# Block-sparse attention in a fused transformer layer: the selection, diagonal and band masks as VectorE minima on the exponentials, with the mask rows brought through DRAM

**Profile.** How to read it: one execution, slowest core, us unless ns; L and a number is a source line. 1 busy time by engine, 2 the same in 40 slices (tenths; PEclk the granted TensorE clock), 3 DMA queues, 4 the chain that set the end, 5 groups by cost and what they waited for, 6 DMA issues and landing times.

```text
span 2518.6 us, 43449 instructions; the slowest of 8 cores (2508.2 to 2518.6 us)
## 1 busy us (share of the span) xinstructions
PE 2381.6 (95%) x17616; PEld 1325.1 (53%) x17616; DVE 603.0 (24%) x1366; ACT 525.9 (21%) x888; POOL 138.0 (5%) x261
## 2 busy tenths in 40 slices
PE   2468999999999999999999999999999999999999
PEld 2345776676777666644444444444444444444444
DVE  5624333343433334326300000001100000000000
ACT  4402333333333343335200000000000000000000
POOL 1011000000001000100000000000000000000000
PEclk9978999999999999999999999999999999999999
DMA  9977445545444531492443444434343439545520
GB/s 232 237 137 126 82 88 94 101 85 105 90 86 87 109 75 48 97 232 87 84 84 70 82 75 76 81 70 84 69 82 71 80 73 172 122 102 122 114 66 34
DMA packets 60144, 252.57 MB, mean 100 GB/s; under 512 B 7728, under 2 KB 8240, under 8 KB 45616
## 3 DMA queue, kind: packets, MB, share of 16 engines
q0 software_dynamic: 37008, 184.76, 41.5%
q1 hardware_dynamic: 22944, 65.03, 7.9%
HBM read 405.15 MB, written 16.78 MB: 168 GB/s over the span
## 4 chain that ended last, share of the span: by engine, by line
PE 84%; DMA 9%; DVE 4%; issue 1%; ACT 1%; SPq 0%; DVEq 0%; ACTq 0%; POOL 0%; POOLq 0%
PE PS L928 35%; PE PS L944 18%; PE PS L627 10%; PE PS L641 7%; DMA ARENA<-ARENA 4%; PE PS L721 4%; DMA ARENA<-xtok 3%; PE PS L814 2%; PE PS L853 2%; PE PS L822 2%; DMA ARENA<-wmod 2%; PE PS L699 1%; DVE ARENA L1153 1%; PE PS L774 1%; DVE ARENA L1144 1%
## 5 line engine op out<-in xcount | busy, mean ns | idle before, releaser
L928 PE MATMUL PS<-ARENA 128*128 128x512 bf16 x4096 | 886.1, 379 | 3.5 <-DVE ARENA L1347 3.5
L928 PEld LDWEIGHTS PS<-ARENA 128*128 128x128 bf16 x4096 | 401.1, 98 | 488.3 <-issue 6.5
L944 PE MATMUL PS<-ARENA 128*128 128x512 bf16 x2048 | 442.2, 379 | 0.0
L627 PE MATMUL PS<-ARENA 128*128 128x512 bf16 x1440 | 345.7, 381 | 0.0
L944 PEld LDWEIGHTS PS<-ARENA 128*128 128x128 bf16 x2048 | 200.4, 98 | 241.6
L1022 ACT ACTIVATE ARENA<-PS 128x512 bf16<-128x512 f32 x352 | 210.5, 598 | 465.9 <-PE PS L822 310.2
L1347 DVE TENSOR_TENSOR ARENA<-ARENA,PS 128x512 bf16<-128x512 bf16 x128 | 87.9, 688 | 775.7 <-ACT ARENA L1072 775.7
L641 PE MATMUL PS<-ARENA 128*128 128x128 bf16 x4096 | 257.1, 220 | 0.0
L1072 ACT ACTIVATE ARENA<-PS 128x512 bf16<-128x512 f32 x128 | 76.4, 598 | 784.1 <-PE PS L928 783.7
L641 PEld LDWEIGHTS PS<-ARENA 128*128 128x128 bf16 x4096 | 238.3, 98 | 2.8 <-issue 0.6
L627 PEld LDWEIGHTS PS<-ARENA 128*128 128x128 bf16 x1440 | 132.9, 98 | 129.3 <-issue 3.1
(11 more groups left out here) (106 smaller groups left out, 1264.2 us busy)
## 6 DMA issues: line engine op xcount, KB each, us to landing
ARENA<-wu POOLq DMA_DIRECT2D x64, 1024.0 KB, 7.8
ARENA<-wmod POOLq DMA_DIRECT2D x96, 512.0 KB, 12.1
ARENA<-wl POOLq DMA_DIRECT2D x32, 1024.0 KB, 9.1
ARENA<-wqkv POOLq DMA_DIRECT2D x48, 512.0 KB, 9.6
ARENA<-xtok SPq DMA_DIRECT2D x16, 1024.0 KB, 18.0
ARENA<-ARENA SPq DMA_DIRECT2D x96, 128.0 KB, 3.2
ARENA<-wo POOLq DMA_DIRECT2D x16, 512.0 KB, 21.4
ARENA<-xoT SPq DMA_DIRECT2D x16, 512.0 KB, 12.6
```

The source lines that it names most:

```text
L627: mm = e.matmul(bank(F_BANK[t]), wqkv_sb[:, n % 2, part, dc, :], hT[:, dc, i * 512:(i + 1) * 512], start=(dc == 0), stop=(dc == NDC - 1))
L928: mm = e.matmul(bank(2 * ((k + 2) % 4) + proj), wu_sb[:, hc % 4, proj, dc, :], h2[:, hf, dc, :], start=(dc == 0), stop=(dc == NDC - 1))
L944: mm = e.matmul(bank((2 * dc + hf + 4) % 8), wl_sb[u % 8][:, hl, :], act_at(part * 32 + hl)[:, hf * 512:(hf + 1) * 512], start=(part == 0 ...
```

**Old kernel.**

- time, median of 3 runs: 2524.61 us (2522.39 to 2526.63)
- profiled execution: its own time; span of its slowest core: 2520.1 us; 2518.6 us
- spans of the eight cores: 2508.2 to 2518.6 us
- TensorE matmuls, busy: 2381.6 us (95%)
- VectorE / ScalarE / GpSimd, busy: 603.0 (24%) / 525.9 (21%) / 138.0 us (5%)
- chain that ended last: TensorE 84%, DMA 9%, VectorE 4%

**Computes.**

```python
k_cmp = k.reshape(b, nb, 64, H, HD).mean(axis=2)
s_cmp = einsum('bnhd,bmhd->bhnm', q, k_cmp) * scale
p_cmp = softmax(where(cmp_mask, s_cmp, -1e30))
imp = p_cmp + 2.0 * cur_blk                      # the query's own block always counts
sel = top_k(imp, 8)[1]                           # 8 of 32 blocks of 64 keys, for each query and head
blk_sel = one_hot(sel, nb).sum(-2) > 0
slc_mask = blk_sel[..., idx // 64] & causal
s_full = einsum('bnhd,bmhd->bhnm', q, k) * scale
o_slc = einsum(softmax(where(slc_mask, s_full, -1e30)), v)
swa_mask = causal & (idx[:, None] - idx[None, :] <= 64)
o_swa = einsum(softmax(where(swa_mask, s_full, -1e30)), v)
o = o_cmp * g_cmp + o_slc * g_slc + o_swa * g_swa
```

**Patch.**

- The W slots go away: a head has 18 slots, and TensorE multiplies only K by Q in them.
- ScalarE writes the unmasked exponentials into one of eight buffers. For the ten slots of a head that hold the band, VectorE writes `min(P, band)` of their blocks to a buffer of its own (`PW`), in the six that hold a diagonal it takes the minimum with a triangle in place, and for all 18 slots it takes `min(P, M)` in place (`select`). A table entry is 2^127 where a value is kept and 0 where it is dropped.
- The selection rows (now 2^127 for a selected block) are stored from `T_sb` to DRAM, two stores for each head with SyncE waiting for each. From there each row of a mask, one key block of 64 keys, is loaded to 64 partitions at once: two DMAs for each segment of a slot, 48 for each head, into eight mask buffers. They share SyncE's queue with the swaps.
- The products with V are made some slots later than before (`PV_AT`).
- Around it: the modulation tiles are taken over 12 heads instead of 13 and use two other buffers, two instead of four tiles of the output weights are loaded early, and one wait ahead of a load of the feed-forward network is gone.

```diff
-KEYOFF = -32768.0
+KEEP = 2.0 ** 127
...
-    c["swam"] = np.concatenate([first, gen], 1).astype(BF)
-    c["tri"] = (KEYOFF * (tk > tq).astype(np.float32)).astype(BF)
+    c["swam"] = (KEEP * np.concatenate([first, gen], 1)).astype(BF)
+    c["tri"] = (KEEP * (tk <= tq).astype(np.float32)).astype(BF)
...
 def _slots():
     out = []
     for g in range(2):
-        for wi in range(2):
-            segs = []
-            for a in range(2):
-                jl = 2 * wi + a
-                segs.append((4 * g + jl, jl * 128, 128, a * 256))
-                segs.append((8 + 4 * g + jl, jl * 128, 128, a * 256 + 128))
-            out.append(("W", g, segs))
         c0 = 4 * g
         for o in (0, 8):
-            out.append(("D", g, [(o + c0, 0, 512, 0)]))
+            out.append((g, [(o + c0, 0, 512, 0)]))
         for o in (0, 8):
-            out.append(("D", g, [(o + c0 + 1, 128, 384, 0), (o + c0 + 3, 384, 128, 384)]))
-        out.append(("D", g, [(c0 + 2, 256, 256, 0), (8 + c0 + 2, 256, 256, 256)]))
+            out.append((g, [(o + c0 + 1, 128, 384, 0), (o + c0 + 3, 384, 128, 384)]))
+        out.append((g, [(c0 + 2, 256, 256, 0), (8 + c0 + 2, 256, 256, 256)]))
...
+BAND = {5 * g + k: [(jl, a, 8 * a + jl) for jl, a in b]
+        for g in range(2) for k, b in enumerate([[(0, 0)], [(0, 1)], [(1, 0), (3, 0)],
+                                                 [(1, 1), (3, 1)], [(2, 0), (2, 1)]])}
+BSEQ = {p: k for k, p in enumerate(sorted(BAND))}
+TRI_SEQ = {p: k for k, p in enumerate(p for p in sorted(BAND) if BAND[p][0][1] == 0)}
+
+PV_AT = {3: [("W", 0), ("W", 1)], 4: [("W", 2), ("W", 3)], 5: [("W", 4), ("D", 0), ("D", 1)],
+         6: [("D", 2), ("D", 3)], 7: [("D", 4)],
+         9: [("W", 5), ("W", 6)], 10: [("W", 7), ("W", 8), ("W", 9)],
+         11: [("D", 5), ("D", 6)], 12: [("D", 7), ("D", 8)], 13: [("D", 9), ("D", 10)],
+         14: [("D", 11), ("D", 12)], 15: [("D", 13)], 16: [("D", 14)], 17: [("D", 15)],
+         18: [("D", 16)], 19: [("D", 17)]}
+G_END = {0: 7, 1: 19}
+MASK_AT = {}
+for _p in range(NSL):
+    MASK_AT.setdefault((2, 3, 4, 4, 5, 6, 7, 8)[_p] if _p < 8 else _p, []).append(_p)
+NP, NM = 8, 8
...
-LATE_SLOTS = 6
+LATE_SLOTS = 5
...
+    if h < 12:
+        at[3] = [("MG", h, 0)]
+        at[9] = [("MG", h, 1)]
     if h >= 1:
         at[5] = [("OT", h - 1, 1)]
     if n < H:
-        at[16] = [("SC", n, 0)]
-        at[20] = [("T", n, 0)]
-        at[21] = [("T", n, 1)]
+        at[14] = [("SC", n, 0)]
+        at[17] = [("T", n, 0), ("T", n, 1)]
...
-MG_OF = [("MG", c // 5, 0 if c % 5 < 3 else 1) for c in range(64)]
+MG_OF = [("MG", c * 24 // 64 // 2, c * 24 // 64 % 2) for c in range(64)]
...
-MOD_SLOT = [i % 8 for i in range(32)] + [i % 4 for i in range(64)]
+MOD_SLOT = [i % 8 for i in range(32)] + [(0, 1, 8, 9)[i % 4] for i in range(64)]
...
+    sel_dr = nc.dram_tensor("sel_dr", [2, 32, OT], BF16, kind="Internal").ap()
...
-    P_sb = V_(B + 57472, [128, 4, 512], BF16)
+    P_sb = [V_(B + 57472 + 1024 * i if i < 4 else DD + 4096 + 1024 * i, [128, 512], BF16)
+            for i in range(NP)]
...
+    M_sb = V_(DD + 24576, [128, NM, 512], BF16)
...
+    WO_OFF = [DD + 16384, DD + 20480, A, A + 4096] + [A + 4096 * dc for dc in range(4, NDC)]
+    wo_sb = [V_(o, [128, NDC, 128], BF16) for o in WO_OFF]
...
+        def swap(p):
+            h, i = p // 3, p % 3
+            second = ("Q", h, 1) if i == 0 else ("K", h, 2 * i - 1)
+            e.wait_ge(f_evA, ACT_NO[second])
+            if p >= 2:
+                e.wait_ge(rope_done, p - 1)
+            e.dma_start(out=swp[0:64, p % 2, :], in_=raw[64:128, p % 2, :]
+                        ).then_inc(sw_ld[p % 2], 16)
+            e.dma_start(out=swp[64:128, p % 2, :], in_=raw[0:64, p % 2, :]
+                        ).then_inc(sw_ld[p % 2], 16)
+        def store_sel(h, g):
+            e.wait_ge(f_evA, ACT_NO[("T", h, g)])
+            cols = slice(g * 512, (g + 1) * 512)
+            e.dma_start(out=sel_dr[h % 2, :, cols], in_=T_sb[32:64, h % 2, cols]
+                        ).then_inc(sel_st, 16)
+            e.wait_ge(sel_st, 16 * (2 * h + g + 1))
+        def load_mask(h, p):
+            g, segs = SLOTS[p]
+            gs = h * NSL + p
+            if gs >= NM:
+                e.wait_ge(pm_rdy, gs - NM + 1)
+            for (c, q0, wd, c0) in segs:
+                for k in range(2):
+                    src = sel_dr[h % 2, 2 * c + k:2 * c + k + 1, g * 512 + q0:g * 512 + q0 + wd]
+                    e.dma_start(out=M_sb[64 * k:64 * k + 64, gs % NM, c0:c0 + wd],
+                                in_=src.broadcast_to([64, wd])).then_inc(m_ld[gs % NM], 16)
+        def masks_ahead(h):
+            store_sel(h, 0)
+            for p in range(5):
+                load_mask(h, p)
+            store_sel(h, 1)
+            for p in range(5, NM):
+                load_mask(h, p)
+        for i in range(3):
+            swap(i)
+        masks_ahead(0)
         for h in range(H):
-            if h == H - 1:
+            if h == H - 2:
                 e.wait_ge(f_full, F_NO[("V", H - 2, 3)] + 1)
                 for dc in range(3):
                     load_xo(dc)
-            for i in range(3):
-                p = 3 * h + i
-                second = ("Q", h, 1) if i == 0 else ("K", h, 2 * i - 1)
-                e.wait_ge(f_evA, ACT_NO[second])
-                if p >= 2:
-                    e.wait_ge(rope_done, p - 1)
-                e.dma_start(out=swp[0:64, p % 2, :], in_=raw[64:128, p % 2, :]
-                            ).then_inc(sw_ld[p % 2], 16)
-                e.dma_start(out=swp[64:128, p % 2, :], in_=raw[0:64, p % 2, :]
-                            ).then_inc(sw_ld[p % 2], 16)
+            swaps = _rope_pos(h)
+            for p in range(NM, NSL):
+                load_mask(h, p)
+                for i in swaps.get(p - NM + 3, ()):
+                    swap(3 * (h + 1) + i)
+            for q in range(NSL - NM + 3, NSL):
+                for i in swaps.get(q, ()):
+                    swap(3 * (h + 1) + i)
+            if h + 1 < H:
+                masks_ahead(h + 1)
...
-        for dc in range(4):
+        for dc in range(2):
             load_wo(dc)
         e.wait_ge(f_full, F_NO[("V", H - 1, 3)] + 1)
-        for dc in range(4, NDC):
+        for dc in range(2, NDC):
...
-        e.wait_ge(wo_ps, 20)
...
         def scores(h, p):
-            kind, g, segs = SLOTS[p]
-            gs = h * NSL + p
+            g, segs = SLOTS[p]
             if p == 0:
                 e.wait_ge(rope_done, 3 * h + 3)
-            if kind == "D":
-                e.wait_ge(f_evA, ACT_NO[("T", h, g)])
             bank_free(("S", h, p))
             sb = bank(F_BANK[("S", h, p)])
-            n = 0
-            for (c, q0, wd, c0) in segs:
+            for n, (c, q0, wd, c0) in enumerate(segs):
                 qs = slice(g * 512 + q0, g * 512 + q0 + wd)
                 mm = e.matmul(sb[:, c0:c0 + wd], K_sb[:, h % 2, c * 128:(c + 1) * 128],
-                              Q_sb[:, h % 2, qs], start=(n == 0), stop=(kind == "W" and n == 3))
-                n += 1
-            if kind == "D":
-                for (c, q0, wd, c0) in segs:
-                    qs = slice(g * 512 + q0, g * 512 + q0 + wd)
-                    diag = c < 8 and c >= 4 * g
-                    end = c0 + wd == 512
-                    mm = e.matmul(sb[:, c0:c0 + wd], eexp[:, c * 128:(c + 1) * 128],
-                                  T_sb[:, h % 2, qs], start=False, stop=end and not diag)
-                    if diag:
-                        mm = e.matmul(sb[:, c0:c0 + 128], ident, tri, start=False, stop=end)
+                              Q_sb[:, h % 2, qs], start=(n == 0), stop=(n == len(segs) - 1))
             mm.then_inc(s_full, 1)
 
+        def pv_band(h, p):
+            g = SLOTS[p][0]
+            grp = 2 * h + g
+            e.wait_ge(pw_rdy, 10 * h + BSEQ[p] + 1)
+            if p == 0:
+                e.wait_ge(f_evV, DVE_NO[("V", h, 3 if h < H - 1 else 2)])
+                if h == 0:
+                    e.wait_ge(init_rdy, 6)
+            elif g == 1 and h == H - 1:
+                e.wait_ge(f_evV, DVE_NO[("V", h, 3)])
+            for jl, a, c in BAND[p]:
+                if a == 0 and grp >= 1:
+                    e.wait_ge(cmb, 4 * (grp - 1) + jl + 1)
+                mm = e.matmul(bank(jl)[:, 129:258], PW[:, jl, a, :],
+                              V_sb[:, h % 2, c + 4 * g, 0:129], start=(a == 0), stop=False)
+            mm.then_inc(pw_used, 1)
         def pv(h, p):
-            kind, g, segs = SLOTS[p]
+            g, segs = SLOTS[p]
             gs = h * NSL + p
-            grp = 2 * h + g
-            if kind == "W":
-                e.wait_ge(pw_rdy, 4 * h + WSEQ[p] + 1)
-                if p == 0:
-                    e.wait_ge(f_evV, DVE_NO[("V", h, 3 if h < H - 1 else 2)])
-                    if h == 0:
-                        e.wait_ge(init_rdy, 4)
-                elif g == 1 and h == H - 1:
```

(140 more changed lines are left out.)

**After the run.** New time over old: 1.1495, so slower.

The changed kernel took 2905.33 us (median), the kernel before 2525.62 us: a ratio of 1.1495, 95% interval 1.147 to 1.1521. It is slower by 380 us. The profiled execution took 2898.85 us, with a span of 2897.3 us on its slowest core.

What follows compares the result with a forecast made beforehand. The prediction took TensorE to set the time in the heads: 2524.6 us less 83 us of removed work gives 2441, plus 27 us allowed for late masks gives 2468 us, range 2434 to 2555.

Steps and rivals of the forecast that it cites:

- allowance of 1.7 us a head for late masks: At the start of each head, late masks and the products held behind them cost 1.7 us, 27 us in all.
- VectorE's new work "fits": In the heads, VectorE's added minima, less 4 dropped, cost 9 us more on top of 20, within about 50 us.
- TensorE loses 5.2 us of work in each head: In each head, TensorE sheds expansions, band products and triangles: 5.2 us, 83 us for 16 heads, all on the path.
- the forecast 29: VectorE's busy time in a head, in us: 9 more on top of 20.
- the 2441 us that the prediction had with no waiting: Whole kernel: 2524.6 us less 83 us of TensorE work in 16 heads, if nothing waits.
- The strongest way to the other side: Heads: 56 SyncE issues (26 us), stores and masks landing after 9 us; TensorE waits 6 us or more; 2540 us.

**Why the prediction was wrong.**

**The main cause.** The change took 2905 us instead of 2526 because the selection masks now come through DRAM with 50 transfers for each head, the first needed right at its start, in the same in-order queue as the swaps for the rotation, and VectorE and TensorE stand for them. With the transfers left out from the second head on, the 18 minima kept, the kernel took 2540 us: 365 of the 379 us are theirs, and the masks of the first head are still in that kernel. The step of the prediction that failed is the allowance of 1.7 us a head for late masks, where they cost 24.0 us. A second, smaller one is that VectorE's new work "fits", where 4.3 us a head were lost without any late mask. For each head, with 5.55 and 3.83 heads in 300 us of the two traces:

| us a head | before | after |
|---|---|---|
| TensorE busy | 53.5 | 54.1 |
| TensorE idle | 0.6 | 24.2 |
| total | 54.1 | 78.3 |

**"TensorE loses 5.2 us of work in each head": right.** The expansions, triangles and band products are gone, so TensorE should be busy for 48.3 us. With the mask transfers and the later weights both left out it was busy for 48.5 us a head, at a clock of 0.99. In the change it was busy for 54.1 (with 1.4% of its matmul records missing), because the granted clock fell from 0.99 to between 0.81 and 0.88 in the heads. Eight matmuls of 512 columns took 1.73 us before. In a slow stretch of the trace after, they took twice that:

```profile
988.87 3.62 PE PS L679 x8
```

The clock was low behind pauses, and with the mask transfers left out from head 1 on it was back at 0.97, with 49.9 us busy. So some 5.8 us a head are a consequence of the idle time, not a second cause. The page "TensorE: Matmul & The Clock Gate" of the Trainium skill, in "Part 1: The HAM clock gate", says that the throttled state is the default and that activity releases it; the trace without mask transfers agrees (1.00 up to a pause of 1.83 us, 0.57 soon behind it, and 1.00 again once TensorE was busy without a gap).

**VectorE has 9 us more in a head of 50, "that fits": the smaller failed step, and the one that is easy to repeat.** The sizes were right. The selection minimum took 0.42 us, the small minima 0.22 to 0.29 us, and VectorE was busy for 29.8 us in a head (165.8 us in 5.56 heads, without mask transfers) against the forecast 29. The conclusion was wrong. A share of 55% says nothing of when. Before, the products of the selected blocks with V needed only ScalarE, so VectorE stood 105.0 of 300 us for late swaps while TensorE idled 3.3; now each product with V waits for VectorE's in-order queue. The wait before, in 700 to 1000 us (total, times, longest):

```profile
DVE ARENA L1144 <- DMA ARENA<-ARENA: 105.0, 12, 14.6
```

Without mask transfers from the second head on TensorE idled 4.1 us a head instead of 0.6, and its clock was a little lower; heads 1 to 15 (first exponential of head 1 to the last of all, 294.1 to 1090.3 us, and 265.9 to 1075.0 before) took 53.1 us each instead of 53.9. Of the 5.2 us only 0.9 arrived. Leaving the later Q, K and V weights out as well brought 53.1 down to 51.9 us, and VectorE's waits for swaps from 28.7 to 9.3 us in 300, so late swaps explain a part; how the rest divides between the minima, the longer way from exponential to product and the small changes around it wasn't tried.

**"1.7 us a head for late masks": mis-sized by more than ten times.** It measured 24.0 us (heads 1 to 15 took 77.1 us, against 53.1 without the transfers). The prediction had the pieces and didn't put them in a row. It named a store, its landing, issues of 0.46 us one after another and a landing of 9.5 us under the weights' traffic, but doesn't say how 1.7 us come out of them. Three things were missed:

- The second store is issued behind sixteen mask loads, and SyncE waits for it. It landed after 15.56 to 20.46 us in the heads looked at. With both stores ahead of the loads they landed after 3.3 us at most in 300 us, and the kernel took 2745 us, 159 less.
- The swap for the next head's Q stands in the same queue behind 34 mask issues, and was issued 44 us after the selection rows were ready. With the swaps issued by ScalarE the kernel took 2738 us, 167 less. With both changes it took 2728 us, so the two are largely one wait. The page "DMA: Bandwidth & Descriptors" of the Trainium skill, in "Queues, rings and completion order", says that SP and ACT (SyncE and ScalarE) own one queue row each, on the same 16 DMA engines. The trace agrees as far as it goes: a second hardware queue appears in it and the swaps no longer wait for the masks' issues, but they land in 4.2 us instead of 2.6.
- At that moment three transfers of Q, K and V weights and two of modulation weights are under way. With both orders mended, leaving the later Q, K and V weights out brought the kernel from 2728 to 2617 us, but the same removal without mask transfers gave 22. So masks and weights cost each other some 90 us beside what either costs alone (an estimate: two of the four kernels ran once).

**The whole gap.** Between the 2441 us that the prediction had with no waiting and the measured 2905 lie 464 us. Read from the first exponentials of the heads, 15 x 24.0 = 360 us are late masks in heads 1 to 15, 15 x 4.3 = 65 us the gain that doesn't come without them, and 37 us head 0, which took 87.8 us where 55.5 less 5.2 was forecast. That makes 462.

**The strongest way to the other side, 6 us or more a head and 2540 us: the right kind of cause, four times too small.** It named the number of issues and stores and masks that land late, but not the wait for the second store behind the loads, nor the swap behind the masks. How 26 us of issues and landings of 9 us come to 6 us it doesn't say. In the trace they follow one another: 4 + 12.5 + 15.6 + 11.3 us until the swap is issued.

**What stays open.** With both orders mended and without the later weights the kernel still took 2617 us, against 2518 with masks left out from the second head on too. VectorE's waits for masks (6.8 us a head) are of the size of these 99 us, and both the issues (0.6 us each, 48 a head) and the landing of the transfers stand in its chain. What either is worth wasn't settled: the kernel with half the issues took 3013 us, for another reason.

**What to carry to other kernels.**

Work taken off the busiest engine pays only if its substitute doesn't put a slower, in-order path in front of that engine: before moving a mask to VectorE, list who waited for VectorE before and who will after. When many small transfers are added to a queue, write the queue out in order with the time of each issue (0.6 us here) and the landing behind each wait, and look at what stands last in it, here a swap that has nothing to do with masks. Put stores that the issuing engine waits for ahead of loads that it doesn't wait for (159 us here), and give transfers on the critical path another issuing engine than bulk ones (167 us; both together 176).

**What the runs showed of the hardware.**

- A store of 32 KB landed in 1.5 us at best, in at most 3.3 us in the 300 us looked at when it was issued ahead of the mask loads, in 7.2 to 9.4 us behind sixteen of them without the weights' traffic, and in 15.6 to 20.5 us behind them with it.
- Issuing a transfer to 64 partitions took 0.60 us in the median and 0.44 to 1.6 us in the changed kernel. Eighteen in a row took 11.3 us with the DMA engines at a share of 0.27 to 0.36, and sixteen in a row 12.5 us at a share of 1.0.
- Merging two rows, each broadcast to 64 partitions, into one transfer made an issue take 2.5 us in the median and 25 us at the longest, with the DMA engines at a share of 0.14 to 0.17 behind the weights' burst, near the 0.125 that two engines of sixteen would be. The Trainium skill, page "DMA: Bandwidth & Descriptors", section "Why a DMA increments its semaphore by 16 and not by 1", says that a transfer spreads over the largest number of engines up to 16 that divides the slowest dimension of both access patterns (dimensions of size 1 left out). The source's slowest dimension was 2 here, and the trace agrees with two engines. Each of the two transfers that it replaced had 64 there.
